# Another order of a decoder pass on all engines: values product first, x2's turn later, second half of the scores first

## The edit

The same instructions stand in another order in the lists of TensorE, ScalarE, VectorE and GpSimd. The values product of C comes before the second cross maximum instead of behind it, x2's turn moves behind the cross values product, v of S moves ahead of self_max, and the second half (c = 1) of the self scores is shifted and exponentiated first, the first half near the end of the pass. The semaphore counts follow.

```diff
...
                 pe.wait_ge(Z["act_kxT"], b + 1)
                 pe.wait_ge(Z["act_mask"], b + 1)
                 if S_on:
-                    pe.wait_ge(Z["act_sexp"], KC * (b + 1) + 2 - u)
+                    pe.wait_ge(Z["act_sexp"], KC * (b + 1) + 1 + u)
                 for n in range(2):
                     rows = slice(GD * n, GD * n + GD)
                     pe.matmul(U[u][0:T, n, 0:S], top(qxT[rows, u * T:(u + 1) * T]), top(kxT[rows, 0:S]),
...
             def self_shift(b, c):
-                pe.wait_ge(Z["pool_D"], KC * b + c + 1)
+                pe.wait_ge(Z["pool_D"], KC * (b + 1) - c)
                 for n in range(2):
                     mm = pe.matmul(V[c][0:T, n, 0:HQ * T], ones[0:T, 0:T],
                                    neg_diag[:, HC * c + HQ * n:HC * c + HQ * n + HQ, :], start=False, stop=True)
...
                 pe.wait_ge(Z["act_v"], b + 1)
                 if not isinstance(b, int) or b > 1:
                     pe.wait_ge(Z["dve_x2"], b - 1)
-                pe.wait_ge(Z["act_sexp"], KC * b + c + 1)
+                pe.wait_ge(Z["act_sexp"], KC * (b + 1) - c)
                 for o in range(KC):
                     for q in range(HQ):
                         h = HC * o + HQ * c + q
                         mm = pe.matmul(pvT_ps[HV * q:HV * q + HV, h // HQ, :], v1[:, h, :],
                                        prob[:, HC * c + HQ * (q // HT) + HT * o + q % HT, :], start=True, stop=True)
-                if c == KC - 1:
+                if c == 0:
                     mm.then_inc(Z["pe_pv"], 1)
             def pv_turn(b):
...
             pe.wait_ge(Z["ones_ready"], 1)
             def iteration(i, N_on=True, S_on=True, C_on=True, L_on=True, R_on=True, Q_on=True):
                 N, S, C, L, R, Q = i + 2, i + 1, i, i - 1, i - 2, i - 3
+                if C_on:
+                    self_pv(C, 1)
+                if C_on:
+                    self_pv(C, 0)
                 if L_on:
                     cross_max(L, 1, C_on)
-                if C_on:
-                    self_pv(C, 0)
-                if C_on:
-                    self_pv(C, 1)
+                if S_on:
+                    qk(S)
                 if Q_on:
                     router_count(Q)
-                if S_on:
-                    qk(S)
                 if C_on:
                     pv_turn(C)
                 if L_on:
...
                 if L_on:
                     cross_exp_last(L)
                 if S_on:
+                    v(S)
+                if S_on:
                     self_max(S, 0)
-                if C_on:
-                    x2_turn(C)
                 if S_on:
                     self_max(S, 1)
                 if L_on:
                     cross_pv(L, C_on)
+                if C_on:
+                    x2_turn(C)
                 if S_on:
                     self_scores(S)
-                if S_on:
-                    self_shift(S, 0)
                 if C_on:
                     q_proj(C)
                 if L_on:
...
                     self_shift(S, 1)
                 if L_on:
                     out_proj(L)
-                if C_on:
-                    q_turn(C)
                 if R_on:
                     x3_turn(R, C_on)
-                if S_on:
-                    v(S)
+                if C_on:
+                    q_turn(C)
+                if S_on:
+                    self_shift(S, 0)
                 if R_on:
                     router_logits(R)
                 if N_on:
...
                 copy(qxT[:, :], qxT_ps).then_inc(Z["act_qT"], 1)
             def self_exp(b, c):
-                act.wait_ge(Z["pe_sexp"], KC * b + c + 1)
+                act.wait_ge(Z["pe_sexp"], KC * (b + 1) - c)
                 act.wait_ge(Z["pe_pv"], b)
                 act.activation(prob[:, HC * c:HC * c + HC, :].rearrange("p (a h) t -> p a (h t)", a=2),
                                V[c][0:T, :, 0:4 * T], ACT.Exp, scale=HD ** -0.5).then_inc(Z["act_sexp"], 1)
...
                 if L_on:
                     cross_exp(L, (0, 1))
                 if C_on:
-                    mask_op(C)
+                    ctx_k_copy(C)
                 if L_on:
                     cross_exp(L, (2,))
                 if S_on:
-                    squares(S)
+                    v_copy(S)
                 if C_on:
                     x2_copy(C)
                 if C_on:
-                    ctx_k_copy(C)
-                if C_on:
                     ctx_v_copy(C)
-                if S_on:
-                    self_exp(S, 0)
+                if C_on:
+                    mask_op(C)
                 if L_on:
                     enc_copy(L)
                 if C_on:
...
                 if C_on:
                     q_copy(C)
                 if S_on:
-                    v_copy(S)
+                    self_exp(S, 0)
                 if N_on:
                     x_copy(N)
+                if S_on:
+                    squares(S)
             act.wait_ge(Z["ones_ready"], 1)
             x_copy(0)
...
                     cross_max(L)
                 if Q_on:
                     gate_place(Q)
+                if S_on:
+                    q_expand(S, 0)
                 if C_on:
                     self_out(C)
+                if S_on:
+                    q_expand(S, 1)
                 if C_on:
                     stats2(C)
-                if S_on:
-                    q_expand(S, 0)
-                if S_on:
-                    q_expand(S, 1)
-                if C_on:
-                    apply2(C)
                 if N_on:
                     stats1(N)
                 if S_on:
                     self_max(S, 0)
+                if C_on:
+                    apply2(C)
                 if S_on:
                     self_max(S, 1)
+                if C_on:
+                    k_rope(C)
                 if L_on:
                     cross_enc(L)
-                if C_on:
-                    k_rope(C)
                 if C_on:
                     q_rope(C)
                 if N_on:
...
             def diag(b):
                 pool.wait_ge(Z["pe_sexp"], KC * b)
-                for c in range(KC):
+                for c in reversed(range(KC)):
                     pool.wait_ge(Z["dve_smax"], KC * b + c + 1)
                     plain(pool)
                     pool.affine_select(neg_diag[:, HC * c:HC * c + HC, :],
...
                                         in_=meta[:], in_offset=None).then_inc(Z["meta_sent"], 16)
             def iteration(i, N_on=True, S_on=True, C_on=True, L_on=True, Q_on=True):
-                N, S, C, L, Q = i + 2, i + 1, i, i - 1, i - 3
+                N, S, C, L, R, Q = i + 2, i + 1, i, i - 1, i - 2, i - 3
                 if L_on:
                     diagx(L)
-                if C_on:
-                    rstd2(C)
                 if Q_on:
                     scatter(Q)
-                if S_on:
-                    diag(S)
+                if C_on:
+                    rstd2(C)
                 if N_on:
                     rstd1(N)
                 if S_on:
-                    rstd_ctx(S)
+                    diag(S)
                 if L_on:
                     rstd3(L)
+                if S_on:
+                    rstd_ctx(S)
             pool.wait_ge(Z["ones_ready"], 1)
             rstd1(0)
```

More of the change, by code:

```diff
@@ L666, in iteration @@
                     out_proj(L)
+                if R_on:
+                    x3_turn(R, C_on)
                 if C_on:
                     q_turn(C)
-                if R_on:
-                    x3_turn(R, C_on)
                 if S_on:
-                    v(S)
+                    self_shift(S, 0)
                 if R_on:
@@ L887, in iteration @@
                 if C_on:
-                    ctx_k_copy(C)
+                    ctx_v_copy(C)
                 if C_on:
-                    ctx_v_copy(C)
-                if S_on:
-                    self_exp(S, 0)
+                    mask_op(C)
                 if L_on:
@@ L1133, in iteration @@
                     gate_place(Q)
+                if S_on:
+                    q_expand(S, 0)
                 if C_on:
                     self_out(C)
-                if C_on:
-                    stats2(C)
-                if S_on:
-                    q_expand(S, 0)
                 if S_on:
@@ L1142, in iteration @@
                 if C_on:
-                    apply2(C)
+                    stats2(C)
                 if N_on:
@@ L1378, in iteration @@
             def iteration(i, N_on=True, S_on=True, C_on=True, L_on=True, Q_on=True):
-                N, S, C, L, Q = i + 2, i + 1, i, i - 1, i - 3
+                N, S, C, L, R, Q = i + 2, i + 1, i, i - 1, i - 2, i - 3
                 if L_on:
                     diagx(L)
+                if Q_on:
+                    scatter(Q)
                 if C_on:
                     rstd2(C)
-                if Q_on:
-                    scatter(Q)
-                if S_on:
-                    diag(S)
                 if N_on:
```

## The computation

```python
x = x + attn(layernorm(x), Wq, Wk, Wv)                      # 16 heads of 16, no mask
x = x + xattn(layernorm(x), ctx, mask, rms_scale, q_w, kv_w, out_w)
#   rmsnorm, q (4 heads of 64), one k/v head over 375 context rows, rope, masked softmax, projection
x = x + ffn(layernorm(x), w_red, wg, w1, b1, w2, b2)        # router: the best of 8 experts for each token, gelu
```

## Where the time went without the edit

| what | value |
|---|---|
| median of 3 runs | 898.22 us (896.99 to 898.38) |
| profiled execution | 901.73 us, span 900.0 us |
| busy over the span | PE 841.2, PEld 718.6, DVE 519.1, ACT 457.5, POOL 358.4 us |
| 70 to 500 us (the loop) | PE busy 428.80 of 430.00 us, granted clock 1.00 |
| 600 to 895 us (experts) | PE busy 270.25 of 295.00 us |
| one pass in the chain, first self_max to first self_max | 300.66 to 318.23 us |
| other pieces of the chain in that pass | router logits 0.30, cross_max 0.31 + 0.16 and 0.17 + 0.16, self_pv 0.90 us |

### Its profile

The page is one execution under the profiler, slowest core; times in us unless marked ns, Lnnn a source line. Parts: engine busy times, 40 slices in busy tenths (PEclk is TensorE's granted clock), DMA queues, the critical chain, the costliest instruction groups (busy, mean ns, idle before and its releaser), DMA issues.

```text
span 900.0 us, 25971 instructions
## 1 busy us (share of the span) xinstructions
PE 841.2 (93%) x7669; PEld 718.6 (80%) x7670; DVE 519.1 (58%) x1596; ACT 457.5 (51%) x1317; POOL 358.4 (40%) x495
## 2 busy tenths in 40 slices
PE   3799999999999999999999999974999999999993
PEld 2578888888888888888888888754899999999993
DVE  2567778877777877787787778633222222222221
ACT  1355665665566556556655655511454455445551
POOL 1323443453454445435444543312243334444331
PEclk9799999999999999999999999965999999999997
DMA  5222343343334333322222226142112111111110
GB/s 152 87 72 79 92 117 83 90 96 95 83 91 110 91 88 92 102 60 67 71 60 59 60 69 185 39 150 69 43 54 56 49 50 49 52 51 50 52 49 10
DMA packets 37916, 69.15 MB, mean 77 GB/s; under 512 B 11442, under 2 KB 23201, under 8 KB 37506
## 3 DMA queue, kind: packets, MB, share of 16 engines
q1 hardware_dynamic: 31826, 55.93, 23.1%
q0 software_dynamic: 6064, 12.89, 4.7%
HBM read 57.25 MB, written 12.46 MB: 77 GB/s over the span
## 4 chain that ended last, share of the span: by engine, by line
PE 90%; DVE 2%; issue 1%; ACT 1%; DMA 1%; POOL 0%; ACTq 0%; SPq 0%; DVEq 0%; POOLq 0%
PE pair L726 14%; PE bank L736 13%; PE bank L584 9%; PE bank L411 7%; PE bank L455 6%; PE pair L535 5%; PE bank L420 4%; PE pair L517 3%; PE pair L524 3%; PE bank L597 3%; PE bank L468 3%; PE bank L566 3%; PE pair L539 3%; PE bank L462 3%; PE pair L486 2%; PE pair L504 2%
## 5 line engine op out<-in xcount | busy, mean ns | idle before, releaser
L769 ACT ACTIVATE arena<-bank 128x224 f32<-128x224 f32 (+2 forms) x323 | 122.7, 391 | 146.4 <-PE bank L455 47.7
L726 PEld LDWEIGHTS pair<-arena 128*128 128x128 f32 x1120 | 132.0, 194 | 4.5 <-ACT arena L769 2.8
L726 PE MATMUL pair<-arena 128*128 128x128 f32 x1120 | 132.5, 277 | 2.3 <-ACT arena L769 2.3
L736 PE MATMUL bank<-mem,arena 128*128 x560 | 126.8, 379 | 1.5 <-ACT arena L948 1.5
L736 PEld LDWEIGHTS bank<-mem,arena 128*128 128x128 f32 x560 | 103.7, 190 | 14.6 <-issue 1.9
L1325 POOL TENSOR_SCALAR arena<-arena 112x1 f32<-112x1 f32 x96 | 39.3, 410 | 186.9 <-DVE arena L977 184.3
L948 ACT ACTIVATE arena<-pair,arena 128x128 f32<-128x128 f32 x280 | 76.2, 383 | 59.6 <-PE bank L736 57.9
L411 PE MATMUL bank<-ident,arena 112*128 112x112 f32 (+2 forms) x546 | 86.4, 272 | 15.0 <-DVE arena L981 11.1
L843 ACT ACTIVATE probx<-pair,arena 125x448 f32<-125x448 f32 x96 | 57.4, 632 | 74.1 <-PE pair L539 74.1
L1264 DVE COPY arena<-mem 128x1024 f32 x35 | 24.3, 694 | 116.4 <-PE pair L726 115.4
L411 PEld LDWEIGHTS bank<-ident,arena 112*128 112x128 f32 (+2 forms) x546 | 64.5, 144 | 26.4 <-issue 17.1
(11 more groups left out here) (141 smaller groups left out, 1481.3 us busy)
## 6 DMA issues: line engine op xcount, KB each, us to landing
arena<-in_ctx SPq DMA_DIRECT2D x32, 375.0 KB
ctxT<-in_ctxT SPq DMA_DIRECT2D x32, 375.0 KB, 3.0
mem<-in_w SPq DMA_DIRECT2D x20, 512.0 KB, 7.9
mem<-in_w SPq DMA_DIRECT2D x2, 3072.0 KB, 13.8
mem<-in_x SPq DMA_DIRECT2D x32, 112.0 KB, 7.1
x_rows<-arena SPq DMA_DIRECT2D x32, 112.0 KB, 1.9
x_rows<-mem SPq DMA_DIRECT2D x32, 112.0 KB, 2.0
arena<-in_b SPq DMA_DIRECT2D x1, 1024.0 KB, 4.9
```

The lines of the kernel that those rows point to most:

```text
L726: mm = pe.matmul(hT_ps[odd][:, k, :], w1_now[:, c, P * k:P * k + P], xsT[:, c, :], start=(c == 0), stop=(c == KC - 1))
L736: mm = pe.matmul(y_ps, hidT[:, k, :], w2[:, e, FC + k, :], start=(k == 0), stop=(k == FC - 1))
L769: return act.activation(dst, src, ACT.Copy)
```

## On the chip

Slower: a run takes 1.8% more time than it did.

The changed kernel takes 913.78 us (median; 913.11 to 916.2) against 898.3 us of before: ratio 1.0179, 95% interval 1.016 to 1.0198. The profiled execution has a span of 912.3 us against 900.0. The forecast of 894.0 us missed on the wrong side.

The account below looks back on a forecast made before the run. TensorE was taken to bound the kernel; 0.2 and 0.10 us saved, less 0.14 and perhaps 0.1, gave 0.06 to 0.16 us per pass, 2 to 5 us of 898.22 over 30 passes. Forecast 894.0 us, range 888 to 900.

Parts of the forecast that it names:

- TensorE bounds the pass.: Repeated pass: TensorE busy 428.80 of 430.00 us, the chain of waits matmuls from end to end, one wait of 0.03 us.
- The saving on TensorE, 0.06 to 0.16 us a pass.: TensorE's pass: savings less costs of new neighbours, 0.06 to 0.16 us less over 30 full passes, 2 to 5 us.
- the two self_max side by side: TensorE: the second self_max, 0.41 us plus 0.03 wait when apart, estimated at 0.22 next to its like, about 0.2 less.
- 0.1 for x2's turn: TensorE: x2_turn costs 0.34 us behind bf16 rows, two transposes behind fp32 cost 0.24, so 0.10 less.
- the parted cross maxima: TensorE: values product parts the two cross_max, the second loses its neighbour, 0.31 us for 0.17, 0.14 more.
- up to 0.1 for v: TensorE: v now stands behind bf16 rows, perhaps 0.1 us more per pass.
- Diagonals, rotations and x2's copy also come in time by my count.: New waits: claimed that these operands, too, are ready in time; no size given.
- The strongest way to the other side, ScalarE's queue holding up the values product.: ScalarE's in-order queue late by some 0.7 us, values product waits 0.3 each pass, about 905 us; slower had chance 0.15.
- the exponential: Self attention's second exponential, 0.92 us, starts behind late self_shift; 1.46 us of TensorE work should cover it, about 0.4 spare.

## Looking back

### Why the prediction was wrong

The main cause of the slowdown from 898.3 to 913.8 us is that VectorE's k_rope (the rotation of the context keys) and GpSimd's two diagonals of the self maxima now run at the same time and hold each other up. k_rope's last product takes 1.23 us instead of 0.56, cross_enc (the normalised result of cross attention) stands behind it on VectorE, and TensorE's transpose of that result waits. Adding one wait to the changed kernel, so that the diagonals start when k_rope ends, brought it to 897.8 us, 16.0 us less. With the squares of the context rows also back in their old place the same wait was worth 14.9 us, from 907.95 to 893.04, and the pass fell from 17.84 to 17.33 us (0.51 us over some 30 passes is 15.3). Nearly all of this lies at that transpose: from the start of the cross queries' product (L468) to the end of the transposes behind it (L411) TensorE needs 2.14 us with the squares back (309.88 to 312.02), and 1.64 us with the diagonals held back as well (303.48 to 305.12).

**TensorE bounds the pass.** This was right of the kernel before and is right of the best variant, the changed kernel with the diagonals behind k_rope and the squares back: from 70 to 500 us neither shows TensorE waiting for VectorE or GpSimd. It stopped being so in the changed kernel, where TensorE waits 8.0 us for cross_enc in that stretch.

**The saving on TensorE, 0.06 to 0.16 us a pass.** The sum took 0.2 us for the two self_max side by side and 0.1 for x2's turn, less 0.14 for the parted cross maxima and up to 0.1 for v. The mechanism was right and the size too small: the best variant's pass takes 17.33 us against 17.58, a saving of 0.25. The mis-sized term is that of the two self_max. In the chain of the kernel before they cost 0.35 + 0.41 us and 0.03 of wait apart; in that of the best variant they cost 0.38 together, 0.41 less and not 0.2:

```profile
316.85 0.38 PE pair L486 x16
```

In the same chains x2's turn falls from 0.34 to 0.20 us, the cross maxima cost the 0.14 more that was forecast, and v's product nothing more (0.87 in both). Other products with new neighbours, which the sum left out, take back a part: that of the cross queries costs 1.05 us instead of 0.87, that of the router logits 0.44 instead of 0.30.

The best variant then gains 4.9 us (893.04 against 897.9, ratio 0.9945). That this lies inside the 2 to 5 us of the sum is luck: 0.25 us over 30 passes is 7.5, and the spans of the two profiled executions differ by 8.0 (900.0 and 892.0). The profiled execution of the kernel before, 901.73 us, is above all its other runs on record; which part of the kernel was shorter in those is open, as only this one has a trace.

**"Diagonals, rotations and x2's copy also come in time by my count."** This is the step that failed. It put the new waits of these operands at nothing, without numbers, and names no instructions that would run beside one another. In the changed kernel the diagonals begin at 313.44 us, when the second maximum is done, and k_rope runs on VectorE from 313.22 us. Its last product and the diagonals become longer, the result of cross_enc comes late, and TensorE waits up to 0.4 us for it in each of 24 passes, 8.0 us together.

The trace shows which instructions that hits. In the names of the profile arena and mem are in SBUF, bank and pair in PSUM. The products of k_rope read both operands from SBUF, and the diagonals read SBUF too. In the changed kernel the last of the four products is stretched, while the three short ones ahead of it keep their length (350, 253 and 252 ns) and the diagonals are longer. The product of cross_enc (L1067), with one operand in PSUM, took 0.43 us beside a diagonal, as long as in the kernel before. The Trainium skill, page "SBUF — State Buffer", section "SBUF: two separate sides", says that VectorE and GpSimd share one pair of ports as an exclusive lock, held for a whole instruction, and that whichever comes second fully blocks; a VectorE operation with two SBUF inputs takes part in this against a GpSimd operation that reads SBUF. The traces agree: 560 against 1228 ns for the product, 985 against about 1300 ns for one diagonal. What the experiments show is that running side by side is the cause; that it is the ports is the page's account, and no run here sets it apart from another one.

**The strongest way to the other side, ScalarE's queue holding up the values product.** The direction had been named with 905 us, but not the wait. No matmul of that product waits for the exponential in the changed kernel, as forecast; only its weight loads pause, 6.9 us over 24 passes. They do so for 6.8 us over 24 passes in the kernel before, where the profile does not name the exponential, and for 7.1 us over 25 in the best variant.

**What the count also left out: a list on one engine gates the work of another.** The prediction does not mention the squares. At the end of ScalarE's pass they hold up the context rows' load, and x's load behind it. With the squares put back the changed kernel took 907.95 us, 5.8 us less. Most of that is not in the passes: at the start of the loop TensorE waited 5.29 us for the set-up of the router weights and 1.15 with the squares back, 4.1 us. A step of that set-up stands on GpSimd behind the norm of the context rows, and the norm began at 28.10 us, when the squares were done, against 23.19 with the squares back. Issuing x's load ahead of the rows' load alone gave 1.8 us, though the load of x was 7% of the chain that ended last.

On the way from the kernel before to the changed one this makes 4.9 us gained by the rest of the order, 14.9 lost to the overlap and 5.8 lost to the late squares. These are the distances from one variant to the next, so that they add up (15.8 against 15.5 measured) confirms nothing by itself, and in the other order the sizes are a little different: with the diagonals already held back, putting the squares back gave 4.8 us, from 897.81 to 893.04.

**A theory that fell.** k_rope's place ahead of cross_enc looked like the cause, since the waiting product is in cross_enc. With cross_enc put first the kernel took 925.26 us: k_rope then lay beside the diagonals with more of its products, the first two grew from 351 and 253 to 655 and 897 ns, and k_turn, the transpose of the keys, waited instead. Place alone was not the fault; what ran beside it was.

### What to carry to other kernels

When a schedule is changed on several engines, count not only whether each operand comes in time, but also which instructions of VectorE and GpSimd now run at the same time, and whether both work on SBUF. The profile showed this as a longer mean of an unchanged instruction (1227 against 561 ns for k_rope's last product), not as a wait of that instruction. And a load in the chain that ended last need not be worth the whole difference: here moving it gave 1.8 of 15.5 us.

### What was not expected of the hardware

A select on GpSimd and a product on VectorE that run side by side both became longer, the first by about 0.3 us (985 to 1301 ns, the means from 70 to 500 us) and the second by 0.67 us (561 to 1227 ns), while the second maximum of the kernel before, a reduction out of PSUM beside a diagonal, kept its length: the two maxima took 2.09 us there, and 1.08 to 1.09 us each in the changed kernel, where no diagonal ran beside them. It was there to be read in the kernel before, in the other direction and off the path: a one-column scaling on GpSimd (L1325), 0.19 us elsewhere, took 1.03 us at 304.61 us, where VectorE ran cross_enc and k_rope.
